# Scoring stage of a graph-attention layer: normalisation on GpSimd, leaky ReLU as two sums in column groups of TensorE

### Which function is being tuned?

```python
x = _layernorm(x + _L2_gnn_ref(...), axis=-1)
...
Xq = (H @ W_lin.T).reshape(bt, n, h, dh)
Xv = (H @ W_val.T).reshape(bt, n, h, dh)
Qs = Xq[:, src]
Kt = Xq[:, dst]
e = jnp.einsum('behd,hd->beh', jax.nn.leaky_relu(Qs + Kt, LRELU_SLOPE), a)
e = e + jnp.log(A0[src, dst] + EPS)[None, :, None]
e_t = e.transpose(1, 0, 2)
m = jax.ops.segment_max(e_t, src, num_segments=n)
ex = jnp.exp(e_t - m[src])
denom = jax.ops.segment_sum(ex, src, num_segments=n)
attn = ex / denom[src]
...
x = _layernorm(x + _L3_gnn_ref(...), axis=-1)
```

### Which lines change?

In the scoring stage:

- The third LayerNorm is applied by GpSimd, in four `tensor_scalar` operations a tile that write straight into `XS`; ScalarE's application and GpSimd's copy go. The shift (minus mean times reciprocal root, 128 x 4) stays one VectorE operation whose two inputs lie in SBUF.
- Q and V leave PSUM in one ScalarE copy of 512 columns for each half tile, and one VectorE subtraction of 512 columns makes both low parts; a strided address puts Q into a slot and V into its place. GpSimd's low part goes.
- The leaky ReLU becomes a sum: ScalarE writes 0.2 x and 0.8 relu(x), each in one operation over 1,024 columns (two banks), and TensorE adds their products with `a`. VectorE's maximum goes. Each batch has its 32 rows of the score bank, in a column group of its own (`tile_position=(0, 32 b)`), with two fp32 matmuls over 256 columns where there was one; `a_heads` has 32 columns, not 16 for each batch. ScalarE copies 128 rows of scores, and four small stores take the place of one.
- The order of steps and their delays differ, all tiles are written out without a loop, and the first half's softmax ends in this stage. Buffers that are no longer needed are shared (`x3T` lies in the LSTM's weights).

Left out of the diff are the constants `HR = 32` and `QS = 8`, the preparation of `a_heads`, buffers moved to another scope, and counts of semaphores of the stores.

```diff
@@ -944,8 +945,10 @@
         with Scope(nc) as l2:
-            H_hi = l2.sb("H_hi", [P, GROUPS, P, GB], F32R)
-            H_lo = l2.sb("H_lo", [P, GROUPS, P, GB], F32R)
+            T_hi = l2.sb("T_hi", [P, QS + NB, P], F32R)
+            T_lo = l2.sb("T_lo", [P, QS + NB, P], F32R)
+            V_hi, V_lo = (T[:, QS:QS + NB, :] for T in (T_hi, T_lo))
+            H_hi, H_lo = (V.rearrange("p b d -> p (b d)").rearrange("p (g t b) -> p g t b", g=GROUPS, b=GB) for V in (V_hi, V_lo))
             with Scope(nc) as sc:
...
@@ -1310,24 +1312,28 @@
             with Scope(nc) as sc:
                 hs = sc.sb("hs", [P, 2, TB, P])
                 z2 = sc.sb("z2", [P, 2, TB, P])
-                x3 = sc.sb("x3", [P, 2, TB, P])
-                x3T_hi = sc.sb("x3T_hi", [P, 2, TB, P], F32R)
-                x3T_lo = sc.sb("x3T_lo", [P, 2, TB, P], F32R)
-                x3l_done = sc.sem("x3l_done")
-                Q_hi = sc.sb("Q_hi", [P, 2, TB, P], F32R)
-                Q_lo = sc.sb("Q_lo", [P, 2, TB, P], F32R)
-                V = sc.sb("V", [P, 2, TB, P])
-                L = sc.sb("L", [P, 2, 2, TC])
+                W_hi, W_lo = (W[:, :, :].rearrange("p k c -> p (k c)") for W in (WT_hi, WT_lo))
+                x3T_hi, x3T_lo = (W[:, 0:2 * TC].rearrange("p (s b d) -> p s b d", s=2, b=TB) for W in (W_hi, W_lo))
+                L_lin = sc.sb("L_lin", [P, 2, 2 * TC])
+                L_pos = sc.sb("L_pos", [P, 2, 2 * TC])
                 n2 = Norm(sc, "n2", eps[:, 0:1])
                 pT = sc.ps("pT")
                 pX = sc.ps("pX")
                 pQV = [sc.ps(f"pQV{i}") for i in range(2)]
-                pE = [sc.ps(f"pE{i}") for i in range(2)]
+                pE = sc.ps("pE", [P, 2 * TC])
                 pS = sc.ps("pS")
-                hs_done, tr_done, z_done, x3_done, kept, trx_done, x3T_done, qv_ps, qv_copied, q_lo, v_lo, e_ps, zs_done, l_done, s_ps, s_sb = (
-                    sc.sem(n) for n in ("hs_done", "tr_done_f", "z_done_f", "x3_done", "kept", "trx_done", "x3T_done", "qv_ps", "qv_copied", "q_lo",
-                                        "v_lo", "e_ps", "zs_done", "l_done", "s_ps", "s_sb"))
+                hs_done, tr_done, z_done, x3_done, trx_done, x3T_done, x3l_done, qv_ps, qv_hi, qv_lo, e_ps, lin_done, pos_done, s_ps, s_sb = (
+                    sc.sem(n) for n in ("hs_done", "tr_done_f", "z_done_f", "x3_done", "trx_done", "x3T_done", "x3l_done", "qv_ps", "qv_hi", "qv_lo",
+                                        "e_ps", "lin_done", "pos_done", "s_ps", "s_sb"))
                 soft = Softmax(0, soft_buf, *soft_tables)
+
+                def two_places(T, t, s, q):
+
+                    slot, home = TB * s + 2 * q, QS + TB * t + 2 * q
+                    return bass.AP(T, slot * P, [[(QS + NB) * P, P], [P, 2], [(home - slot) * P, 2], [1, P]])
+
+                def by_half(bank):
+                    return bank[:, :].rearrange("p (b v d) -> p b v d", b=2, v=2)
                 with nc.Block() as block:
                     @block.gpsimd
...
@@ -1337,44 +1343,37 @@
                                 pool.wait_ge(tr_done, t - 1)
                             pool.tensor_tensor(hs[:, s, :, :].rearrange("p b t -> p t b"), tile_in(H_hi, at).bitcast(F32), tile_in(H_lo, at).bitcast(F32), ALU.add).then_inc(hs_done, 1)
-                        def keep(t, s, j, at):
-                            pool.wait_ge(x3_done, TB * t + TB)
-                            pool.tensor_copy(XS[:, ds(t * TB, TB), :], x3[:, s, :, :]).then_inc(kept, 1)
-
-                        def v_low(t, s, j, at):
-                            pool.wait_ge(qv_copied, 2 * t + 2)
-                            pool.wait_ge(hs_done, GT * at[0] + GT)
-                            tl = ds(t * TB, TB)
-                            pool.tensor_tensor(V_lo[:, tl, :], V[:, s, :, :], V_hi[:, tl, :].bitcast(F32), ALU.subtract).then_inc(v_lo, 1)
-                        pipeline(pool, NT, [(0, whole), (4, v_low), (2, keep)])
+                        def apply2(t, s, j, at):
+
+                            pool.wait_ge(n2.sh_done, t + 1)
+                            for b in range(TB):
+                                pool.tensor_scalar(XS[:, TB * t + b, :], z2[:, s, b, :], n2.rs[:, s, b:b + 1], n2.sh[:, s, b:b + 1],
+                                                   ALU.mult, ALU.add).then_inc(x3_done, 1)
+                        pipeline(pool, NT, [(3, apply2), (0, whole)], straight=NT)
                     @block.tensor
                     def _(pe):
                         def turn(t, s, j, at):
                             pe.wait_ge(hs_done, t + 1)
-                            if late(t):
+                            if t:
                                 pe.wait_ge(z_done, t)
-                            elif t:
-                                pe.wait_ge(z_done, 1)
                             for b in range(TB):
                                 ins = pe.transpose(pT[:, P * b:P * b + P], hs[:, s, b, :], ident[:, :])
                             ins.then_inc(tr_done, 1)
                         def turn_x(t, s, j, at):
-                            if late(t):
+                            if t:
                                 pe.wait_ge(x3l_done, t)
-                            elif t:
-                                pe.wait_ge(x3l_done, 1)
                             for b in range(TB):
                                 pe.wait_ge(x3_done, TB * t + b + 1)
-                                ins = pe.transpose(pX[:, P * b:P * b + P], x3[:, s, b, :], ident[:, :])
+                                ins = pe.transpose(pX[:, P * b:P * b + P], XS[:, TB * t + b, :], ident[:, :])
                             ins.then_inc(trx_done, 1)
                         def project(t, s, j, at):
                             pe.wait_ge(x3l_done, t + 1)
                             for q in range(2):
-                                if late(t) or t:
-                                    pe.wait_ge(q_lo, 2 * t + q - 1)
+                                if t:
+                                    pe.wait_ge(qv_lo, 2 * t + q - 1)
                                 for b in (0, 1):
                                     of_b = pQV[q][:, 2 * P * b:2 * P * b + 2 * P]
                                     pe.matmul(of_b, x3T_hi[:, s, 2 * q + b, :], WQV_hi[:, :], start=True, stop=False)
...
@@ -1383,41 +1382,35 @@
                                 ins.then_inc(qv_ps, 1)
                         def gather(t, s, j, at):
+                            if t:
+                                pe.wait_ge(lin_done, t)
+                                pe.wait_ge(pos_done, t)
                             for q in range(2):
-                                pe.wait_ge(q_lo, 2 * t + q + 1)
-                                if late(t) or t:
-                                    pe.wait_ge(l_done, 2 * t + q - 1)
+                                pe.wait_ge(qv_lo, 2 * t + q + 1)
                                 for b in (0, 1):
-                                    for i, part in enumerate((Q_hi, Q_lo)):
-                                        ins = pe.matmul(pE[q][:, NE * b:NE * b + NE], part[:, s, 2 * q + b, :], srcdstT[:, :], start=(i == 0), stop=(i == 1))
-                                ins.then_inc(e_ps, 1)
+                                    for i, T in enumerate((T_hi, T_lo)):
+                                        ins = pe.matmul(pE[:, NE * (2 * q + b):NE * (2 * q + b) + NE], T[:, TB * s + 2 * q + b, :], srcdstT[:, :], start=(i == 0), stop=(i == 1))
+                            ins.then_inc(e_ps, 1)
                         def score(t, s, j, at):
-                            if late(t):
+
+                            if t:
                                 pe.wait_ge(s_sb, t)
-                            elif t:
-                                pe.wait_ge(s_sb, 1)
-                            for q in range(2):
-                                pe.wait_ge(l_done, 2 * t + q + 1)
-                                for b in (0, 1):
-                                    u = 2 * q + b
-                                    ins = pe.matmul(pS[0:BH, 0:NE], a_heads[:, u, :], L[:, s, q, NE * b:NE * b + NE], start=(u == 0), stop=(u == TB - 1))
+                            pe.wait_ge(lin_done, t + 1)
+                            pe.wait_ge(pos_done, t + 1)
+                            for b in range(TB):
+                                for i, L in enumerate((L_lin, L_pos)):
+                                    ins = pe.matmul(pS[HR * b:HR * b + HR, 0:NE], a_heads[:, :], L[:, s, NE * b:NE * b + NE],
+                                                    start=(i == 0), stop=(i == 1), tile_position=(0, HR * b))
                             ins.then_inc(s_ps, 1)
-                        pipeline(pe, NT, [(1, turn), (4, gather), (2, turn_x), (3, project), (5, score),
-                                           (5, at_tiles({13: lambda: soft.turn(pe), 14: lambda: soft.maximum(pe)}))])
```

(94 more changed lines are left out.)

### What does the profiler show before the change?

The page is one execution under the profiler, slowest core; times in us unless marked ns, Lnnn a source line. Parts: engine busy times, 40 slices in busy tenths (PEclk is TensorE's granted clock), DMA queues, the critical chain, the costliest instruction groups (busy, mean ns, idle before and its releaser), DMA issues. The chain is left out here.

```text
span 698.8 us, 12402 instructions
## 1 busy us (share of the span) xinstructions
PE 631.0 (90%) x3662; PEld 528.9 (76%) x3662; DVE 525.1 (75%) x1421; ACT 493.1 (71%) x1005; POOL 273.1 (39%) x303
## 2 busy tenths in 40 slices
PE   7997949999699978989989999999957999979994
PEld 5783439999688866767779998887736777759893
DVE  4985866888546647867878888777648898847896
ACT  3785836998766658777777776665537999925666
POOL 5024227899524434344443333232244655300000
PEclk9998979999999999999999999999986999999998
DMA  5531011111000000000000000000000000001122
GB/s 152 156 109 30 0 41 52 47 45 31 0 1 1 0 1 1 0 0 0 0 1 1 1 2 1 0 1 1 0 0 1 4 5 3 12 11 31 58 65 91
DMA packets 32634, 16.76 MB, mean 24 GB/s; under 512 B 1948, under 2 KB 32584, under 8 KB 32584
## 3 DMA queue, kind: packets, MB, share of 16 engines
q1 hardware_dynamic: 31528, 15.63, 7.7%
q10 hardware_dynamic: 1056, 0.52, 0.3%
HBM read 11.69 MB, written 4.46 MB: 23 GB/s over the span
## 5 line engine op out<-in xcount | busy, mean ns | idle before, releaser
L1231 ACT ACTIVATE G<-pG,lstm_b 128x512 f32<-128x512 f32 (+1 forms) x252 | 155.7, 635 | 66.3 <-PE pG L1220 56.6
L1220 PE MATMUL pG<-H_hi,WT_hi 128*128 128x512 f32 (+2 forms) x252 | 95.9, 381 | 14.8 <-POOL H_lo L1292 9.1
L1220 PE MATMUL pG<-H_hi,WT_lo 128*128 128x512 f32 (+2 forms) x252 | 95.4, 378 | 0.0
L1220 PE MATMUL pG<-H_lo,WT_hi 128*128 128x512 f32 (+2 forms) x252 | 95.0, 377 | 0.0
L1292 POOL TENSOR_TENSOR H_lo<-G,H_hi 128x512 f32 (+2 forms) x36 | 49.5, 1374 | 90.2 <-DVE H_hi L1261 90.2
L1295 POOL TENSOR_TENSOR S_lo<-G,S_hi 128x512 fp32r<-128x512 f32 (+1 forms) x36 | 45.5, 1263 | 80.8 <-DVE S_hi L1263 80.8
L1220 PEld LDWEIGHTS pG<-H_hi,WT_hi 128*128 128x128 f32 x252 | 48.2, 191 | 25.8 <-issue 13.0
L1258 DVE TENSOR_TENSOR G<-G 128x512 f32<-128x512 f32 (+1 forms) x72 | 45.1, 626 | 20.1 <-ACT G L1237 19.4
L132 DVE BATCH_NORM_STATS2 n_st<-z 128x6 f32<-128x128 f32 x256 | 55.8, 281 | 2.2
L1220 PEld LDWEIGHTS pG<-H_hi,WT_lo 128*128 128x128 f32 x252 | 48.0, 191 | 8.5
L1220 PEld LDWEIGHTS pG<-H_lo,WT_hi 128*128 128x128 f32 x252 | 48.2, 191 | 7.7
(11 more groups left out here) (237 smaller groups left out, 1677.6 us busy)
## 6 DMA issues: line engine op xcount, KB each, us to landing
xs_c<-in_x_dram SPq DMA_DIRECT2D x16, 256.0 KB, 2.8
out_dram<-os_ SPq DMA_DIRECT2D x16, 256.0 KB, 2.3
xs_a<-in_x_dram SPq DMA_DIRECT2D x14, 256.0 KB, 3.4
Wn<-in_L_gnn_Wih_dram SPq DMA_DIRECT2D x4, 256.0 KB, 3.3
Wn<-in_L_gnn_Whh_dram SPq DMA_DIRECT2D x3, 256.0 KB, 3.0
xs_a<-in_x_dram ACTq DMA_DIRECT2D x2, 256.0 KB, 3.9
score_rows<-sT SPq DMA_DIRECT2D x16, 16.0 KB, 1.4
eT<-score_rows SPq DMA_DIRECT2D x2, 128.0 KB, 2.1
```

Of the source, the lines that this page charges most:

```text
L1220: ins = pe.matmul(cols(pG[ts.slot][g], ts), w, h, start=(i == 0), stop=(i == len(parts) - 1))
L1231: act.activation(cols(G[:, ts.slot, g, :], ts), cols(pG[ts.slot][g], ts), ACT.Tanh if g == G_ else ACT.Sigmoid, bias=lstm_b[:, 4 * ts.pi + ...
```

### How long did it take before?

| | before |
|---|---|
| median of 3 runs | 702.54 us (700.01 to 702.77) |
| the profiled execution's own time | 700.5 us |
| its span | 698.8 us |
| TensorE busy | 631.0 us (90%) |
| VectorE busy | 525.1 us (75%) |
| ScalarE busy | 493.1 us (71%) |
| GpSimd busy | 273.1 us (39%) |

### What did the forecast say?

TensorE was taken to bound the scoring tile: 5.26 less 1.90 plus 0.95 is 4.3 us, plus 0.4 for hand-overs about 4.7; 16 times 0.55 saves 9 us, the softmax perhaps 1. Forecast 693 us, range 686 to 722.

### What happened to the run time?

The kernel now needs 1.8% less time.

| | before | after |
|---|---|---|
| median of 4 runs | 702.65 us (700.01 to 703.06) | 689.30 us (687.55 to 692.19) |
| span of the profiled execution | 698.8 us | 690.5 us |
| TensorE busy | 631.0 us | 623.0 us |
| VectorE busy | 525.1 us | 511.6 us |
| ScalarE busy | 493.1 us | 475.3 us |

The ratio of the times is 0.9824, with a 95% interval of 0.9801 to 0.9847: 12.4 us less, give or take 1.6 (13.3 by the medians). The two profiled executions are only 8.3 us apart, as the one of after is the longest of its four and had a granted clock of 0.952 of full speed against 0.962; the stages ahead of the scoring stage, which the change leaves alone but for where their buffers lie, ended 4.2 us later in it. So the stages are compared one by one.

The account below looks back on a forecast made before the run.

Parts of the forecast that it names:

- TensorE decides, and its column groups run side by side: Scoring stage: TensorE sets the tile's length; 16 score passes take 0.95 us in four overlapping column groups, 3.8 one behind another.
- At 1.9 us for the scores nothing is won: Scoring stage, TensorE: break-even; if the 16 score passes take 1.9 us, as the 8 before took, there is no gain.
- The rival, that groups overlap only at their borders: Scores on TensorE: 13 of 16 slots, 3.1 us; tile 6.4 us, kernel about 718 us; chance of slower 0.40.
- All three engines must shrink for a gain: Scoring stage: TensorE, ScalarE and VectorE, busy 12.00, 11.74 and 10.90 us of 12, must all get shorter.
- Next to no idle time: Scoring stage before: the prediction's words for TensorE and ScalarE, busy 12.00 and 11.74 us of 12.
- 4.7 us a tile, 9 us in all: Scoring stage: a tile falls from 5.26 to about 4.7 us; 16 times 0.55 is 9 us less.
- the 0.4 us for hand-overs between engines: Scoring tile: an estimated 0.4 us of waiting between engines, added to TensorE's 4.3 us.
- 4.1 forecast: Scoring stage: ScalarE's work a tile falls from 5.26 to about 4.1 us.
- Some stalls of the shift return: Scoring stage, VectorE's shift beside GpSimd's work: 161 ns at the median, 1,091 at worst before; some delays come back.
- The softmax ended earlier gives 1 us: First half's softmax, finished before the last stage instead of in it: perhaps 1 us less.

### Why was the prediction right?

The prediction was 693 us, faster, in a range of 686 to 722; the kernel takes 689.3 us against 702.65 (ratio 0.9824, 0.9801 to 0.9847). The main cause is the length of a tile (4 batches) in the scoring stage, 4.47 us instead of 5.26: the stage fell from 98.6 to 86.0 us, and what follows it takes 78.8 us after 78.7. It rests on TensorE, which runs the 16 passes of the scores (an fp32 matmul is two passes) in four column groups side by side, 1.02 us where 8 passes took 1.84 us, counted to the next matmul. ScalarE's share had to fall with it, and did, from 5.1 to 4.0 us.

- **TensorE decides, and its column groups run side by side.** Right, and the part that was least sure: the prediction gave side by side a little more than even and said that no row settled it, so the direction held by luck in part. With the same 16 passes in one group of 128 columns (3.27 us) the kernel took 722.5 us (one run), and with two groups of 64 that overlap in part (2.79 us) 718.6 us. With nothing in the work of ScalarE, VectorE or GpSimd changed between these kernels and the changed one, 33 and 29 us hang on that overlap.
- **At 1.9 us for the scores nothing is won.** Right: with two groups whose batches alternate in the program the scores took 1.93 us, and the kernel 701.4 us against 700.8 of the kernel before. So the relief of ScalarE and VectorE alone wins nothing.
- **The rival, that groups overlap only at their borders because each group's passes stand together in the program.** It stood behind the chance of 0.40 for a slower kernel, with a time of 718 us (its own terms, 6.4 us a tile, come to about 720), and did not happen with four groups: all four groups' first passes began within 0.06 us, ahead of passes that stand earlier in the program. It is not empty, though. With two groups of 64 columns, whose eight passes each stand together, the overlap was only half, and the order of the batches alone moved the time from 718.6 to 701.4 us. The Trainium skill's rule in "TensorE: Matmul & The Clock Gate", section "The mechanism", that matmuls start strictly in program order, was behind that rival, and the trace of four groups contradicts it: the last batch's passes over `L_lin` had begun by 561.03 us, the first batch's over `L_pos` began at 561.20.
- **All three engines must shrink for a gain.** Too strong. With the column groups alone put into the kernel before, it took 696.2 us, 5.8 us less (4.1 between runs of equal granted clock): TensorE was the busiest at 5.26 us a tile and ScalarE came next at 5.08, at which the tile then stood, with ScalarE busy 49.96 of 50 us. "Next to no idle time" on two engines does not say which of them is the limit and by how much the other lags. But it holds for ScalarE: with the LayerNorm's application put back on it, a tile took 5.33 us and the changed kernel 701.8 us, and 12.5 us of the gain were gone. For VectorE no run tells.
- **4.7 us a tile, 9 us in all.** The term of the sum that was mis-sized is the 0.4 us for hand-overs between engines, added to TensorE's own 4.3 us. The tile came out at 4.47 us, and TensorE is never without work in it. Its own work was a little more than 4.3: the scores fell by 0.82 us (1.84 to 1.02) and not by 0.95, as a pass starts every 0.216 us, and the 1.90 us for 8 passes that the sum used runs on to the end of the last one. 5.26 - 0.82 is 4.44, which leaves 0.03 us for hand-overs. The tile is thus 0.23 us shorter than forecast, 3.7 us over 16 tiles: that is the size of the distance from 693 to 689.3. ScalarE ended at 4.0 us with 4.1 forecast.
- **Some stalls of the shift return.** The shift is VectorE's short operation (128 x 4) ahead of the LayerNorm's application. Wrong here: in the steady tiles it took 161 to 164 ns. With the application on GpSimd, GpSimd waits for the shift and is idle when it runs. When ScalarE applied the LayerNorm instead, GpSimd's sum ran over the shift, which then took 956 ns at the median. The Trainium skill, "GPSIMD Engine Reference", section "Architecture", says that GpSimd's SBUF ports are shared with VectorE; the shift, with both inputs in SBUF, ended at 576.58 us with GpSimd's sum (576.56), which agrees with it.
- **The softmax ended earlier gives 1 us.** Not borne out: with that part alone undone the kernel took 689.2 us against 689.3, where about 1.5 us would show. The exponential comes only behind the last tile's score passes in either case. The sum and the division then stand between the stages, and TensorE, idle for 2.8 us, starts its first gather only behind them. With the part undone it is idle for 2.7 us too, but gathers while VectorE divides. The granted clock in the 13 us behind the scores is 0.74, against 0.87 with the part undone. So VectorE's first weighed values come sooner behind the last copy of scores (5.0 us against 5.6), but TensorE's first products of them later (7.3 against 7.0): from 615 to 621 us its granted clock is 0.51, thus 1.2 GHz for nearly all of it and not 2.4, and a pass of the gather takes 0.63 us, where later ones take 0.39. Why the low clock lasts longer there is not shown.

### What carries over to other kernels?

Where several engines are nearly full, look for the length that each alone would need: moving work off one of them pays only down to the next, so the gains of the pieces do not add up. Here cheaper scores alone gave 4 to 6 us, the relief of the other engines, with the scores at 1.93 us, nothing, and both together 13.3 us. Small products with 32 output columns can be given column groups of their own at little cost to the other engines (here ScalarE's copy of the scores went from 0.35 to 0.38 us, and four small stores replace one); four batches with four passes each then took 1.02 us, where the four passes of one batch alone take about 0.87 (four times 0.216). Where groups are fewer and longer, try them alternating in the program: with two groups the order alone was worth 17 us. When work moves to GpSimd, see what of VectorE's lies beside it: the same short operation took 0.16 us alone and up to 1.25 us beside GpSimd's sum, though most of that delay was hidden here.

### What did the runs show of the hardware?

- TensorE let passes of one column group start ahead of earlier ones of another, in kernels whose program order differs from it: 16 fp32 passes of 256 columns took 3.27 us in one group, 2.79 or 1.93 us in two (by the order of the program), and 1.02 us in four, 3.2 times as fast as in one.
- Within a group an fp32 pass of 256 columns starts every 0.216 us, with 128 weight columns in one group, with 64 in two (12 slots in 2.79 us, to the next matmul) and, about, with 32 in four (4 waves in 1.02 us); with 16 in the kernel before it is 0.21 to 0.23 us.
- A VectorE operation on 128x4 elements with both inputs in SBUF took 0.16 us alone and 0.97 and 1.25 us when it met a GpSimd sum over 128x512 elements, and ended with that sum (576.58 beside 576.56 us, 582.13 beside 582.12).
